# x2's turns behind the first half of the probabilities, and the logits one step later

## What was changed

On PE, the two transposes of x2 (tile t-2) move from behind `project(t, 2)` to behind the turns of the first half of the probabilities, ahead of `project(t, 5)`. The logits' products, which stood between `turn_tile` and the second half of the weighted values, move in front of these transposes and take the tile one step older (t-3); the last tile's logits are taken at the old place in the last step. On ACT the copies of the turned x2 move from behind `squares(t, 1)` to behind `probs_high(t, 0)`, with the copy of the logits in front of them; the copy of the logits ahead of the second `ot_h` pair goes. The output projection now waits for the logits of one tile earlier, and for x2's low part.

```diff
@@ ACT, helper and step @@
+            def take_logits(t, behind):
+
+                wait_for(act, lg_done, t - (behind - 1))
+                act.activation(logits[:, bass.ds(t - behind, 1), :], yb[:, 0:NE + 1].unsqueeze(1), ACT.Copy
+                               ).then_inc(lg_taken, 1)
+
...
                     exponents(t - 1, 1)
                 if has(t, 0):
                     squares(t, 1)
+                if has(t, 0):
+                    squares(t, 2)
+                if has(t, -1):
+                    probs_high(t, 0)
+                if has(t, -2):
+                    act.wait_ge(x2_turned, t - 1)
+                if has(t, -3):
+                    take_logits(t, 3)
                 if has(t, -2):
                     pk, _ = at(k, p, -2)
-                    act.wait_ge(x2_turned, t - 1)
-                    wait_for(act, lg_done, t - 2)
                     turned = yb[:, C:2 * C].rearrange("p (k n) -> p k n", k=KC)
                     act.activation(x2t[:, :, :], turned, ACT.Copy).then_inc(x2_copied, 1)
                     wait_for(act, x2_out[p], pk * 32)
                     act.activation(x2_h[:, p, :, :], turned, ACT.Copy).then_inc(x2_high, 1)
-                if has(t, 0):
-                    squares(t, 2)
-                if has(t, -1):
-                    probs_high(t, 0)
                 if has(t, 0):
                     squares(t, 3)
...
-                    if u == 1 and has(t, -2):
-                        act.wait_ge(lg_done, t - 1)
-                        act.activation(logits[:, bass.ds(t - 2, 1), :], yb[:, 0:NE + 1].unsqueeze(1), ACT.Copy
-                                       ).then_inc(lg_taken, 1)
+                    if u == 1 and isinstance(t, int) and t == T + 1:
+                        take_logits(t, 2)
@@ PE, output projection and step @@
                 if g == 0:
-                    wait_for(pe, lg_taken, t)
+                    wait_for(pe, lg_taken, t - 1)
+                    wait_for(pe, x2_split, t)
...
+            def gate_logits(t, behind):
+
+                pe.wait_ge(x2_split, t - (behind - 1))
+                for kc in range(KC):
+                    ins_ = pe.matmul(yb[:, 0:NE + 1], x2t[:, kc, :], gate_t[:, kc, :],
+                                     start=(kc == 0), stop=(kc == KC - 1))
+                ins_.then_inc(lg_done, 1)
+
...
                     if j == 5 and has(t, -1):
                         turn_probs(t - 1, 0)
-                    if has(t, 0):
-                        project(t, j)
-                    if j == 2 and has(t, -2):
+                    if j == 5 and has(t, -2):
                         pe.wait_ge(xn2_ready, t - 1)
+                        if has(t, -3):
+                            gate_logits(t, 3)
                         for kc in range(KC):
                             ins_ = pe.transpose(yb[:, C + kc * P:C + kc * P + P], xn2[:, p, kc * P:kc * P + P], ident[:, :])
                         ins_.then_inc(x2_turned, 1)
+                    if has(t, 0):
+                        project(t, j)
...
-                    if u == 1 and has(t, -2):
-                        pe.wait_ge(x2_split, t - 1)
-                        for kc in range(KC):
-                            ins_ = pe.matmul(yb[:, 0:NE + 1], x2t[:, kc, :], gate_t[:, kc, :],
-                                             start=(kc == 0), stop=(kc == KC - 1))
-                        ins_.then_inc(lg_done, 1)
+                    if u == 1 and isinstance(t, int) and t == T + 1:
+                        gate_logits(t, 2)
```

## The program it belongs to

```python
xn = layernorm(x)
q, k, v = xn @ Wq + bq, ctx @ Wk + bk, ctx @ Wv + bv      # 16 query heads, 4 key/value heads, 128 wide
q, k = rmsnorm(q) * qn_w, rmsnorm(k) * kn_w
probs = softmax(q @ k.T / sqrt(128) + mask)
x1 = x + tanh(g_xattn) * ((probs @ v) @ Wo)
x2 = layernorm(x1)
logits = x2 @ [gate_w; shared_gate_w].T                   # 8 experts and the shared gate
out = x1 + tanh(g_ffn) * (top-2 experts of x2, by logits, and the shared expert)
```

## Where the time went without the edit

| | before |
|---|---|
| time, median of 3 | 1167.39 us (1165.69 to 1168.54) |
| profiled execution: its own time / its span | 1167.33 us / 1165.6 us |
| 200 to 600 us of the span: PE busy | 393.07 us |
| PEld / DVE / ACT / POOL busy there | 344.98 / 325.39 / 282.01 / 300.22 us |
| granted TensorE clock there | 1.00 |
| attention steps, about | 60 to 740 us of the span |

### Profiler output for the unedited kernel

How to read it: one execution, slowest core, us unless ns; L and a number is a source line. 1 busy time by engine, 2 the same in 40 slices (tenths; PEclk the granted TensorE clock), 3 DMA queues, 4 the chain that set the end, 5 groups by cost and what they waited for, 6 DMA issues and landing times. The chain is left out here.

```text
span 1165.6 us, 27434 instructions
## 1 busy us (share of the span) xinstructions
PE 1090.0 (94%) x8498; PEld 963.3 (83%) x8499; DVE 827.3 (71%) x1718; ACT 680.8 (58%) x2324; POOL 683.3 (59%) x881
## 2 busy tenths in 40 slices
PE   5899999999999999999999999848999799999997
PEld 3688888888888888888888888737877799998886
DVE  5878878887887887888788787647444556663666
ACT  5667775776776677677667767422244355553222
POOL 4677776777777677777767777532765000003773
PEclk9899999999999999999999999769999899999999
DMA  8111211121121112112111211154676444444664
GB/s 290 36 43 47 62 61 46 42 78 42 46 68 53 46 46 74 43 45 72 48 46 51 69 38 34 37 166 156 214 250 214 132 136 131 133 128 141 203 208 127
DMA packets 103152, 113.72 MB, mean 98 GB/s; under 512 B 10169, under 2 KB 90434, under 8 KB 102722
## 3 DMA queue, kind: packets, MB, share of 16 engines
q1 hardware_dynamic: 89666, 87.89, 24.1%
q0 software_dynamic: 6144, 16.79, 4.3%
q10 hardware_dynamic: 7296, 8.46, 2.4%
HBM read 62.76 MB, written 50.33 MB: 97 GB/s over the span
## 5 line engine op out<-in xcount | busy, mean ns | idle before, releaser
L399 ACT ACTIVATE sq_junk<-qk 128x128 bf16<-128x128 f32 x640 | 188.5, 298 | 58.3 <-DVE qk L541 58.0
L1204 POOL DMA_INDIRECT ex_all<-sorted_y,slot x64 | 66.3, 1036 | 185.7 <-DMA sorted_y<-raw_p 166.5
L343 POOL TENSOR_TENSOR rnorm<-meansq,neg_half 128x4 f32<-128x4 f32 x160 | 161.5, 1010 | 12.5
L62 PE MATMUL yb<-wo_h,ot_h 128*128 128x256 f32 x512 | 155.6, 304 | 12.6 <-DVE ot_l L648 12.6
L528 DVE TENSOR_TENSOR qt_l<-turn,qt_h 128x512 f16<-128x512 f32 x128 | 85.6, 689 | 89.1 <-ACT qt_h L489 89.1
L64 PE MATMUL yb<-wo_h,ot_l 128*128 128x256 f32 x512 | 145.2, 284 | 0.0
L63 PE MATMUL yb<-wo_l,ot_h 128*128 128x256 f32 x512 | 144.7, 283 | 0.0
L348 POOL TENSOR_TENSOR qk<-qk,rnorm 128x512 f32<-128x512 f32 x128 | 133.2, 1040 | 10.0
L325 POOL TENSOR_TENSOR probs<-probs,row_max 128x512 f32<-128x512 f32 x64 | 68.9, 1076 | 98.9 <-DVE row_max L565 98.9
L399 ACT ACTIVATION_READ_ACCUMULATOR sq_junk<-qk 128x1 f32 x640 | 121.5, 190 | 0.0
L541 DVE TENSOR_TENSOR qk<-work,bias 128x512 f32<-128x512 f32 x160 | 105.9, 679 | 18.5 <-PE work L64 18.5
(11 more groups left out here) (217 smaller groups left out, 3465.3 us busy)
## 6 DMA issues: line engine op xcount, KB each, us to landing
sorted_x<-zeros SPq DMA_DIRECT2D x32, 288.0 KB, 2.7
raw_p<-sorted_x SPq DMA_DIRECT2D x36, 256.0 KB, 2.8
sorted_y<-raw_p SPq DMA_DIRECT2D x36, 256.0 KB, 2.2
xt<-in_x_dram SPq DMA_DIRECT2D x32, 128.0 KB, 2.2
ct<-in_ctx_dram SPq DMA_DIRECT2D x32, 128.0 KB, 2.2
xr<-in_x_dram SPq DMA_DIRECT2D x32, 128.0 KB, 2.0
x_scratch<-x SPq DMA_DIRECT2D x32, 128.0 KB, 1.7
x_scratch<-xn SPq DMA_DIRECT2D x32, 128.0 KB, 1.8
```

Of the source, the lines that this page charges most:

```text
L62: eng.matmul(out, stat_hi, mov_hi, start=first, stop=False)
L343: pool.tensor_tensor(rnorm[:, s], meansq[:, s], neg_half[:, s], ALU.pow).then_inc(rn_ready, 1)
L399: ins_ = act.activation(sq_junk[:, col:col + HD], qk[:, col:col + HD], ACT.Square, scale=1.0 / QK_GAIN, accum_out=sumsq[:, 4 * j + h:4 * j ...
```

## Forecast, written ahead of the run

It took a per-step chain through ACT's ot_h and DVE's ot_l, not the nearly full PE, as the bound. About 0.4 us later in 30 steps made 12 us more: 1178 us, 8 times in 10 between 1165 and 1189.

## Measured

New time over old: 1.0099, so slower.

The changed kernel took 1180.95 us in the median of 4 executions (1177.44 to 1182.02), the kernel before 1167.97 us beside it (1165.69 to 1169.17): a ratio of 1.0099, 95% interval 1.0077 to 1.0121, so about 9 to 14 us slower.

What follows compares the result with a forecast made beforehand.

Steps and rivals of the forecast that it cites:

- a chain through ACT, and not the nearly full PE, sets the pace: Attention steps: PE waits for DVE's ot_l in all 30 steps looked at, 12.1 us; ACT's lateness at ot_h counts.
- The way back from ot_h to the next first square: From the first output product, PE, qt_h, qt_l, maxima and bias form a tight chain to ACT's squares; no size given.
- taking PE's wait off only brings PE earlier to a wait for ot_l: PE ahead of x2's turns: removing the xn wait, about 0.32 us a step, only brings PE earlier to ot_l.
- ot_h comes 0.4 to 0.6 us later: ACT's ot_h and the first output product come that much later each step; about 0.4 us in 30 steps, 12 us.
- ACT idles about 0.2 us for x2's turns: ACT after the first probabilities, near 501.8: idles until x2_turned near 501.9, where before it had no gap.
- the logits put 0.19 us onto the path: ACT's 0.19 us of the logits move from behind the first ot_h to before it.
- PE reaches the second half's turns some 0.4 us later: PE at the turns of the probabilities' second half: some 0.4 us later, leaving ACT no room to catch up.
- 9.5 us at xn: PE's wait in front of x2's turns, 9.5 us over 30 steps; won if PE's own waits set the pace.
- the other side: Rival: ACT has slack, PE's waits set the pace, about 1157 us; faster by over 0.3% was given 0.14.

## Looking back

### Why the prediction was right

The prediction was 1178 us, between 1165 and 1189, most likely slower, because ot_h on ACT (the high part of the attention's output) would come later in each step. The kernel took 1180.95 us, the kernel before 1167.97 us beside it. The direction and the path through ACT to ot_h held. The size came out nearly right in part by luck, as terms that were too large and a term that was left out about cancelled.

- The main cause. In each step a chain runs from ACT's first square (of the rmsnorm of queries and keys) through ACT to ot_h, then by DVE's low part to PE's output projection, and back by queries, scores and maxima to the next square. On ACT's part lies pt_h, the copy of the turned probabilities, which waits for PE. The two copies of x2 stood ahead of this wait, and even behind them ACT came to it 0.12 us early; the change put them behind it, where their 0.52 us counts in full. pt_h came only 0.35 us earlier for it, in the next step 0.23 us, because PE turned the probabilities no sooner than that. The logits (0.08 us) and a wait for x2's turns (0.09 us) came on top. So ACT's part took 8.07 us before and 8.35 and 8.47 us after in two neighbouring steps. With three of the changed kernel's squares moved ahead on ACT, two in front of pt_h and one in front of the second half's pt_h, and PE's order untouched, both waits were gone, ACT's part was 8.03 us, and the kernel took 1170.45 us beside 1171.97 of the kernel before (0.9989, 0.9972 to 1.0006).
- That a chain through ACT, and not the nearly full PE, sets the pace: held from pt_h on. One needless square there on ACT in the kernel before, 0.19 us long by starts, gave 1174.08 us beside 1169.16. Up to pt_h it is PE that sets the pace, and did so before the change: in the steps compared, pt_h started 0.77 us behind the start of PE's turns of the probabilities in both kernels. The way back from ot_h to the next first square, said to be tight, was the same before and after (14.49 and 14.60 us, 14.62 and 14.52 us).
- That taking PE's wait off only brings PE earlier to a wait for ot_l: held in the main, as its wait at the first output product grew from 12.1 to 20.2 us in 30 steps. But PE also turned the probabilities 0.35 us earlier, and that much of the loss was won back at pt_h.
- That ot_h comes 0.4 to 0.6 us later, about 0.4 us in 30 steps or 12 us: measured 0.34 us in the mean, 10.2 us over 30 steps, and 10.2 us longer from the first ot_h to the last. The timed difference is 13 us, 9 to 14 by the interval; whether something of the second pass comes on top of the steps was not settled.
- That ACT idles about 0.2 us for x2's turns, where before it had no gap: missed in both halves. The wait for x2's turns was 0.09 us. The larger one came in front of pt_h, and there was one before: ACT stood 0.12 us there (the last square started at 501.18, squares follow each other by 0.29, and pt_h started at 501.59), and 0.30 us after (415.63 and 416.22). The prediction names no wait at this place. With x2's turns and copies moved alone, and the logits left where they were, the kernel took 1176.01 us beside 1171.97, with 0.29 us of this wait and none for x2's turns.
- That the logits put 0.19 us onto the path: too large. Their copy lasts 0.18 us but the next one starts 0.08 us behind its start.
- That PE reaches the second half's turns some 0.4 us later, which leaves ACT no room: missed. PE reached them 6.02 us behind ACT's first square (417.89 and 411.87) instead of 5.77 (502.66 and 496.89), 0.25 us later. ACT took them at 418.57, 0.29 us behind the start of its last square, without waiting, where before it had waited 0.05 us.
- That 9.5 us at xn, PE's wait ahead of x2's turns, could be won if PE set the pace: that was a misreading. The row is the idle time of the weight load. In the kernel before, PE's projection products start 0.23 us apart, and x2's turns started 0.31 us (497.44 to 497.75) and 0.27 us (474.92 to 475.19) behind the product before them: the wait broke PE's stream by 0.08 and 0.04 us. When the logits' products alone were put there, 0.36 us of work, PE's next turns came 0.26 us later, and the kernel took 1177.32 us beside 1169.16. The 1157 us of the other side were not to be had by this wait.

The Trainium skill, "TensorE: Matmul & The Clock Gate", section "Architectural detail: the array is 16× 32×32, not 1× 128×128", says that ScalarE's and VectorE's queues are strictly first in, first out, while TensorE may pull weight loads ahead of running products. The trace agrees for ScalarE: ACT stood until 416.22 although the input of its next four squares came from a DVE addition that ran from 414.84 to 415.51, and giving it two of these squares first by program order closed the gap. The part on TensorE was not put to a test here. The same skill, "Perfetto Trace Analysis", section "Identifying the Most-Contended Engine", names the engine with the highest occupancy as the one to optimise first, with TensorE judged by its share of peak arithmetic and its weight loads. By the weight loads that is PE here: PEld was busy 86% of 200 to 600 us before the change and ACT 71%. In these runs taking a wait off PE did not shorten the kernel, while 0.14 us more on ACT's path cost 4.9 us; the wait of PE that counted was the one for ot_l, and it ends when ACT and DVE are done.

### What to carry to other kernels

Where every engine works in program order, find the one instruction at which the fullest engine waits in each step, and measure the path to it by the starts of the instructions on the engine that feeds it; every 0.1 us on that path counted once a step here. Moving work on that engine from in front of a wait to behind it gained only as much as the awaited engine came earlier (0.35 us here), and cost its whole length behind it (0.52 us). Put independent work in front of the wait instead: cutting two loops of four squares in two, so that three squares run earlier, was enough to take back a loss of 1%.

### What the runs showed of the hardware

- An idle time of the weight load is not an idle time of PE: 0.35 us of it at xn stood for 0.08 us between the products.
- ACT overlaps its instructions, so the price of one on a full path is the distance of starts: 0.08 us for a 128x9 copy that lasts 0.18, 0.26 us for a 128x256 copy that lasts 0.38, 0.19 us for a 128x128 square without a sum that lasts 0.30, and 0.29 us with one.
- Two engines set the pace by turns along one path: 0.36 us of the logits' products on PE ahead of its turns of the probabilities brought pt_h 0.26 us later and cost 8.2 us, and one square on ACT behind pt_h brought ot_h 0.14 us later and cost 4.9 us, each about what its delay makes in 30 steps.
